# Row loads shared between two issuing queues, padded images in the row copy, and rows issued ahead of weights in a spectral convolution

## The diff under test

The copy `low_rows` gets 1,024 unused elements (4 KiB) behind the 512 KiB of each image, so that equal rows of neighbouring images lie 516 KiB apart and no longer 512 KiB. A step's 128 rows are loaded by eight transfers of 16 rows. The four of the second 64 rows now go through ScalarE's queue, in its instruction stream between the operands that it writes: those of steps 0 and 1 ahead of unit 3 of step 0, those of step n ahead of unit 2 of step n, there behind a wait until the rows of step n-2 have been stored. In SyncE's queue the weights come behind the store and the load of rows in each turn of the loop, one half in each of the turns n = 2 to 5, where both halves stood ahead of them at n = 1 and n = 3.

```diff
+PAD = 1024
-        low_rows = nc.dram_tensor("low_rows", [2, B, M1, PIX], F32, kind="Internal").ap()
+        low_rows = nc.dram_tensor("low_rows", [2, B, M1 * PIX + PAD], F32, kind="Internal").ap()[:, :, 0:M1 * PIX]
+        low_rows = low_rows.rearrange("s b (m x) -> s b m x", m=M1)
...
+        def load_half(eng, n, s):
+            for g in range(G4):
+                part = slice(s * LOW + g * B, s * LOW + (g + 1) * B)
+                eng.dma_start(L[n % 2][part], low_rows[s, :, NI * g + n]).then_inc(l_in[n % 2], 16)
...
             def load_rows(n):
-                for s in range(2):
-                    for g in range(G4):
-                        part = slice(s * LOW + g * B, s * LOW + (g + 1) * B)
-                        sp.dma_start(L[n % 2][part], low_rows[s, :, NI * g + n]).then_inc(l_in[n % 2], 16)
+                load_half(sp, n, 0)
...
             for n in range(NI):
-                if n % 2 == 1 and n + 3 < NI:
-                    sp.wait_ge(mixed, MIXES * (n + 1))
-                    for s in range(2):
-                        load_weights((n + 3) // 2, s)
                 if n >= 1:
                     store_rows(n - 1)
                     if n + 1 < NI:
                         sp.wait_ge(l_out[(n - 1) % 2], 16 * 2 * G4 * ((n - 1) // 2 + 1))
                         load_rows(n + 1)
+                r = n // 2 + 1
+                if 2 <= r < NI // 2:
+                    sp.wait_ge(mixed, MIXES * (2 * r - 2))
+                    load_weights(r, n % 2)
...
                 for u in range(NU):
+                    if n == 0 and u == 3:
+                        for slot in x_out:
+                            for piece in slot:
+                                act.wait_ge(piece, 16 * len(range(x_out.index(slot), B, XS)))
+                        load_half(act, 0, 1)
+                        load_half(act, 1, 1)
+                    if n >= 2 and u == 2:
+                        act.wait_ge(l_out[n % 2], 16 * 2 * G4 * (n // 2))
+                        load_half(act, n, 1)
```

## The program it belongs to

```python
def _L0_conv_ref(x, w1, w2):
    xc = jnp.transpose(x, (0, 3, 1, 2))
    scale = sqrt(H * W)
    ft = jnp.fft.rfft2(xc, axes=(-2, -1)) / scale
    ft = ft.at[:, :, :m1, :m2].set(_compl_mul2d(ft[:, :, :m1, :m2], w1c))
    ft = ft.at[:, :, -m1:, :m2].set(_compl_mul2d(ft[:, :, -m1:, :m2], w2c))
    out = jnp.fft.irfft(ft, n=W, axis=-1) * scale
    return jnp.transpose(out, (0, 2, 3, 1))

x = x + _L0_conv_ref(_gn(x), w1, w2)     # _gn: (v - mean) / sqrt(var + 1e-5), one channel per group
```

## Where the time went without the edit

| | before |
|---|---|
| device time, median of 3 runs | 622.46 us (620.41 to 624.35) |
| profiled execution: its own time / span | 621.1 / 619.3 us |
| busy PE / DVE / ACT / POOL | 492.6 / 370.9 / 378.7 / 329.4 us |
| loads of low rows: 64 issues of 256 KB, median issue | 0.42 us |
| loads of weights, part of the chain of waits | SyncE waits 19.1 us at L255 for mixing |
| wait of the row corrections (VectorE, L533) for row loads, 400 to 620 us | 41.4 us in 2 waits, 11.2 us in 3 |

### One profiled run, no edit

One profiled execution on the slowest core, in us unless ns is written; L12 is line 12 of the kernel. 1 busy time (PEld: TensorE's weight loads), 2 busy tenths in 40 slices (PEclk: granted clock), 3 DMA queues, 4 the chain that ended last, 5 costly groups with the idle time before them and its releaser, 6 DMA issues.

```text
span 619.3 us, 12380 instructions
## 1 busy us (share of the span) xinstructions
PE 492.6 (80%) x4736; PEld 418.7 (68%) x4736; DVE 370.9 (60%) x672; ACT 378.7 (61%) x994; POOL 329.4 (53%) x330
## 2 busy tenths in 40 slices
PE   0899999999999999999997887599267942985960
PEld 0778888888888888888885676477256741764740
DVE  3558876797779777977755342477064612662661
ACT  1887888788888888888875578065424540462100
POOL 2287678766976697668769956066023330600000
PEclk9999999999999999999999799699779985997886
DMA  8803696659766876686993979999989988989876
GB/s 360 349 2 103 171 268 211 187 170 253 220 183 178 238 230 186 195 207 189 221 220 98 205 202 194 167 203 214 135 204 150 222 174 203 135 204 205 115 160 135
DMA packets 43050, 118.72 MB, mean 192 GB/s; under 512 B 3952, under 2 KB 36720, under 8 KB 36848
## 3 DMA queue, kind: packets, MB, share of 16 engines
q1 hardware_dynamic: 42992, 117.93, 79.8%
HBM read 67.58 MB, written 50.33 MB: 190 GB/s over the span
## 4 chain that ended last, share of the span: by engine, by line
PE 43%; DVE 17%; DMA 15%; ACT 8%; SPq 7%; issue 4%; POOL 3%; POOLq 0%
DVE rows L463 8%; PE bank L574 8%; DMA ubuf<-low_rows 7%; PE bank L587 7%; PE bank L656 7%; ACT fbuf L414 5%; PE bank L560 4%; PE bank L605 4%; PE bank L606 4%; SPq L269 3%; PE bank L634 3%; DMA rows<-low_rows 3%; PE bank L636 3%; DVE rows L533 2%; SPq L261 2%
## 5 line engine op out<-in xcount | busy, mean ns | idle before, releaser
L450 ACT ACTIVATE bd<-spec 32x256 f32<-32x256 f32 x256 | 107.0, 418 | 117.0 <-PE bank L636 113.9
L414 ACT ACTIVATE fbuf<-bank,mb 128x128 f32<-128x128 f32 x512 | 158.5, 492 | 19.7 <-PE bank L574 17.8
L574 PEld LDWEIGHTS bank<-const,bd 128*128 128x128 f32 x1024 | 127.7, 195 | 17.7 <-issue 15.8
L574 PE MATMUL bank<-const,bd 128*128 128x128 f32 x1024 | 134.9, 278 | 2.7 <-ACT fbuf L414 2.7
L463 DVE TENSOR_TENSOR rows<-bank,rows 128x512 f32<-128x512 f32 x104 | 114.9, 1175 | 35.7 <-PE bank L560 35.7
L656 PE MATMUL bank<-const,spec 128*128 128x256 f32 x256 | 75.3, 441 | 59.8 <-DVE ubuf L533 49.2
L372 POOL TENSOR_TENSOR ubuf<-fbuf,mb 128x512 f32<-128x512 f32 x64 | 82.2, 1285 | 44.2 <-issue 40.8
L656 PEld LDWEIGHTS bank<-const,spec 128*128 128x128 f32 x256 | 52.1, 216 | 72.0 <-DVE ubuf L533 52.4
L560 PE MATMUL bank<-const,ubuf 128*128 128x128 f32 x512 | 79.8, 289 | 14.7 <-DVE rows L463 10.4
L560 PEld LDWEIGHTS bank<-const,ubuf 128*128 128x128 f32 x512 | 66.0, 195 | 27.1 <-issue 26.6
L373 POOL TENSOR_TENSOR ubuf<-fbuf,mb 128x512 f32<-128x512 f32 x64 | 82.1, 1283 | 0.0
(11 more groups left out here) (70 smaller groups left out, 763.9 us busy)
## 6 DMA issues: line engine op xcount, KB each, us to landing
out_dram<-rows SPq DMA_DIRECT2D x13, 1024.0 KB, 4.4
low_rows<-rows SPq DMA_DIRECT2D x26, 512.0 KB, 6.3
rows<-x_in_dram SPq DMA_DIRECT2D x9, 1024.0 KB
rows<-x_in_dram SPq DMA_DIRECT2D x18, 512.0 KB
rows<-x_in_dram SPq DMA_DIRECT2D x4, 2048.0 KB
rows<-w_dram SPq DMA_DIRECT2D x16, 512.0 KB, 9.1
ubuf<-low_rows SPq DMA_DIRECT2D x32, 256.0 KB, 10.7
rows<-low_rows SPq DMA_DIRECT2D x32, 256.0 KB, 12.0
```

What stands on the lines that cost most here:

```text
L414: last = nc.scalar.activation(F[:, 1:FW, ch], a_bank[g % 2][:, c * H:(c + 1) * H], ACT.Copy, scale=rstd[:, par * C + ch:par * C + ch + 1])
L450: last = nc.scalar.activation(BD[v % BDN][part, :, :, to * B:(to + 1) * B], sn[part, s, u * KQ:(u + 1) * KQ], ACT.Copy)
L574: last = nc.tensor.matmul(a_bank[g % 2][:, c * H:(c + 1) * H], XC[g % NXC][:, c, :], along_h, start=True, stop=True)
```

## A guess before measuring

It took a cycle between row transfers and engines as the bound: start at 405.6, four iterations of 30 (120), two of 55 (110), last about 16, closing store 13, giving 664 us; 8 in 10 between 636 and 686.

## Measured

Run time went up by 16.6%.

| | before | after |
|---|---|---|
| device time, median | 621.43 us (4 runs beside those of after) | 725.4 us (4 runs) |
| ratio to before | | 1.166, 95% interval 1.1593 to 1.1727 |
| span of the profiled execution | 619.3 us | 725.8 us |

Ratios leave out runs that took over 1.5% more than the fastest of the same kernel; the run whose profile is shown for the last experiment, 657.78 us against 646.98, is one of these.

A forecast was written before the change was run, and what follows sets the result against it.

The forecast's parts named there:

- start of iteration 2: Where the sum begins: iteration 2 was taken to begin at 405.6 us, as in the kernel before.
- four iterations held by the stores: Iterations where ScalarE waits at its third unit for the store of step n-2: 30 us each, 120 in all.
- two iterations held by weights: Mixing of steps 4 and 6 waits 32 us for late second halves, ahead of a further 23: two of 55, 110.
- last iteration, closing store: End of the kernel: the last iteration, without mixing, about 16 us, then the closing store, 13 us.
- Weights, "about 13 us behind rows": Ahead of steps 4 and 6: late weights land in about 13 us behind rows, 9.1 being the median landing.
- The store ahead of these weights, 12 us: After iterations 3 and 5: the store must land, 12 us, before the second half of the weights is asked for.
- The wait for stores, 30 us an iteration: Third unit of mixing: 17 us after the previous iteration's end instead of 9; with 13 for the second half, 30.
- The other side, loads shortened by the spacing: Row loads and stores shorten to about 6 us each, new waits mostly hidden, about 600 us; faster by over 1%: 0.09.

The follow-up runs named there:

- the last experiment: Kernel before, weights behind the rows, both halves of a set asked for at n = 2 and n = 4, all row loads in SyncE's queue: 654.81 us, ratio 1.0469.

## Looking back

### Why the prediction had the right direction and too small a size

**Main cause of the outcome.** The kernel went from 621.4 to 725.4 us (ratio 1.166, 1.1593 to 1.1727) because half of each weight set for steps 4 and 6 was asked for only behind the store and the row load that follow the iteration just ahead of its use (an iteration is the mixing of one step interleaved with the correction of the step before). TensorE then stood 51.6 and 51.5 us for GpSimd's preparation of these weights. The new order of weights and rows alone took 700.9 us, 79 us more than before; with this order undone and all else kept the kernel took 668.4 us. With the order alone, but the second half asked for one turn earlier, together with the first and still behind the rows, it took 654.8 us (ratio 1.0469 against 1.1276), and TensorE's two waits fell from 62.7 and 61.9 to 36.3 and 35.1 us. TensorE's granted clock was 0.50, its lower level of 1.2 GHz, while it stood, but that is no further cause: from the restart of mixing to the end of the corrections it took 23.7 us (535.3 to 559.0), against 23.6 us for an undisturbed iteration before the change (534.5 to 558.1).

**Second cause.** ScalarE, which now issues half of the row loads, waits ahead of its operands for the third unit of mixing until the rows of two steps ago are stored, so mixing is tied to the stores. The split of the loads over the two queues alone took 668.5 us (ratio 1.0742); this wait alone, with all loads in SyncE's queue, 649.2 (ratio 1.0438). What is left of the split's 47 us, about 20, fits two terms of the traces that were not run by themselves: the first correction 12 us later (403.6 against 391.6), and six times 1.78 us in which ScalarE issues four loads, 10.7 us.

**The effects do not add.** The order alone and the split alone cost 79 and 47 us, together 104. With both, TensorE waits for ScalarE's operands 40.9 us in four waits, not 86.3 in six as with the split alone: in steps 4 and 6 the store has landed long before the weights.

**The forecast step by step.** It gave the direction and both new waits, of ScalarE for the stores and of mixing for weights asked for late, and 664 us in a range of 636 to 686. Its sum came out too small, and the measured time lies above the range. Its sum against the trace after:

| term | forecast | trace after | difference |
|---|---|---|---|
| start of iteration 2 | 405.6 | 420.2 | +14.6 |
| four iterations held by the stores | 4 x 30 = 120 | 32.8 + 31.9 + 33.5 + 32.6 = 130.8 | +10.8 |
| two iterations held by weights | 2 x 55 = 110 | 74.1 + 73.8 = 147.9 | +37.9 |
| last iteration, closing store | 16 + 13 | 13.4 + 13.4 | -2.2 |

- *Weights, "about 13 us behind rows": mis-sized, and the largest miss.* From the first issue (504.76) to the start of GpSimd's work (530.42) it took 25.7 us ahead of step 4, and 26.9 (611.03 to 637.94) ahead of step 6. The forecast took the median landing of one transfer, 9.1 us, which runs from that transfer's own issue; but half a set is four transfers of 512 KB, and one issue stood 14.3 us in the queue until the rows ahead were through. The volume would have told: the trace before moved rows alone at 138 GB/s (576 to 588 us) and weights at 206 GB/s (480 to 490 us), and by these rates 2 MB of each are about 15 and 10 us.
- *The store ahead of these weights, 12 us: too small as well.* It landed 18.1 us after the end of the corrections (484.9 to 503.0) ahead of step 4 and 16.8 us after it (592.5 to 609.3) ahead of step 6. The queue was still issuing the first half of the weights when the corrections ended: the store's first issue stood until 487.95 and 593.58. The two terms make 26.6 and 10.8 of the 37.9 us by which the two iterations were longer than forecast.
- *The start of iteration 2: a term that was left out.* The forecast kept the 405.6 us of before, as if the first loads of rows were not touched. ScalarE's loads for steps 0 and 1 now go out at 369.7, while the last weights of the first sets are still in transfer; these weights' median landing rose from 9.6 to 19.9 us, SyncE took 14.3 us to issue its four loads for step 0, where it took 5.9 for eight, and the first correction began at 406.9 instead of 393.3. With the split alone it began at 403.6, with the order alone at 391.8, so the split is what delays it. The Trainium skill, DMA: Bandwidth & Descriptors, section "Issuing engines are not separate DMA queues", says that transfers started by different engines run on the same 16 DMA engines and interleave, and that several issuers save only sequencer time. The trace agrees, with the landing of 9.6 and 19.9 us.
- *The wait for stores, 30 us an iteration: right in kind, 2.7 us short in each.* In iteration 2 the store took 12.9 us from its first issue to the next row load (420.27 to 433.15), where 12 were assumed. From the restart of mixing to the end of the corrections it took 14.6 us (438.4 to 453.0), where 13 were assumed, though the rows that the forecast went by give 14.6 as well (543.5 to 558.1).
- *The other side, loads shortened by the spacing: did not come.* With the spacing alone the kernel took 621.3 us, ratio 1.0004 (0.9974 to 1.0035), and the last row load 19.7 us, 20.3 before.

**What the change did gain.** Rows ahead of weights do make rows come sooner: with the new order alone the first correction of step 2 began at 437.1 us, 452.4 before. TensorE's wait behind the corrections fell too, from 49.2 to 12.5 us, but that is no measure of the gain: with the order undone and all else kept it was 11.5 us. The gain could not show, since TensorE runs mixing and correction in one order, and the mixing ahead of those corrections was now waiting.

### What to carry to other kernels

Before a transfer is moved behind others, find the instruction that needs it, and count back: its wait is the bytes ahead of it in the queue plus its own, at the rates of that stretch, not the landing time of one transfer. A transfer whose buffer is free early should be asked for early: here one turn of the loop was worth some 50 us (ratio to before 1.1276 and 1.0469). The Trainium skill, DMA: Bandwidth & Descriptors, section "Rules for kernel authors", says that to overlap a DMA with computing one issues it early and waits on its semaphore late; these two runs agree. And issuing loads from a computing engine puts their conditions into that engine's order: the wait for a free buffer, harmless in a queue that only moves data, held up the operands of the mixing and cost 27 us when it was added alone (ratio 1.0438).

### What was not expected of the hardware

The row loads, 16 KB in one piece for each partition, moved slower than the weights: in the kernel after, with all engines idle, the DMA engines were 97% busy at 128 GB/s, nine tenths of it rows, and carried 189 GB/s of weights a few microseconds later. With the images 4 KiB further apart and nothing else changed, the last row load took 19.7 us, 20.3 before, so the equal spacing of 512 KiB does not explain it; the cause stays open.
